# Causal results kept in rows by value up to the router, and the experts' low parts without GpSimd

### Which function is being tuned?

```python
# after the first layer, x is 2 x 2048 x 256
q, k, v = split(conv(layernorm(x) * ln1_w + ln1_b) @ attn_w)   # rope on q and k
p = softmax(where(causal, q @ k.T / 4, -1e30))
y = (p @ v) @ proj_w                                           # per head
x = x + y
h = layernorm(x) * ln2_w + ln2_b
e = argmax(h @ router_w)
gate, value = split(h @ expert_wv[e])                          # 256 -> 2 x 1024
x = x + (silu(gate) * value) @ expert_proj[e]
```

### Which lines change?

A causal result stays with one value to a partition. ScalarE copies it to OT as before; four transfers spread each head's sum of weights over 16 partitions of DEN; VectorE takes the reciprocal of the whole 128 x 512 tile, placed behind one of the score reductions; GpSimd multiplies; four transfers store the rows, seven steps later. The transposes are gone from the causal stage and from the head of the router, which loads the rows as the projection's stationary operand, the first batch during the causal stage into the memory of the values it no longer needs. The router's constants are loaded in the causal stage too. The negation of the maxima moves behind their transpose, and the copy into bf16 merges with the reduction. In the expert stage, five low parts are VectorE's; three are a sum in PSUM on TensorE (the weight times the identity, the high part times its negative) copied out by ScalarE; GpSimd has none. The first tile's products with high parts run before it waits for the low ones. The diff, cut to its core:

```diff
+class Results:
+
+
+
+
+
+    def __init__(self, nc, ctx, V, dram):
+        ph = Phase(nc, ctx, "Y")
+        self.N = B * NG * NC
+        self.CHUNKS = [2, 0, 3, 1]
+        self.dram = dram
+        self.OT = ph.right("OT", [P, 2, QC], FP32)
+        self.DEN = ph.right("DEN", [P, 2, QC], FP32)
+        self.YT = [V[:, NT * b:NT * (b + 1), :, :].rearrange("p n h w -> p (n h w)")[:, 0:CH * T].rearrange("p (c t) -> p c t", c=CH)
+                   for b in range(B)]
+        self.ready = ph.sem("ready")
+        self.den_free = ph.sem("den_free")
+        self.den_put = [ph.sem(f"den_put{i}") for i in range(2)]
+        self.inverted = ph.sem("inverted")
+        self.stored = [ph.sem(f"stored{i}") for i in range(2)]
+        self.loaded = [[ph.sem(f"loaded{b}{c}") for c in range(NC)] for b in range(B)]
+
+    def spread(self, sp, n):
...
+        sp.wait_ge(self.ready, n + 1)
+        sp.wait_ge(self.den_free, max(1, n))
+        for j in range(HG):
+            sp.dma_start(self.DEN[HD * j:HD * j + D, n % 2, :],
+                         self.OT[HD * j + D:HD * j + VW, n % 2, :].unsqueeze(1).broadcast_to([1, D, QC])).then_inc(self.den_put[n % 2], 16)
+
+    def invert(self, dve, n):
+        dve.wait_ge(self.den_put[n % 2], 64 * (n // 2 + 1))
+        dve.reciprocal(self.DEN[:, n % 2, :], self.DEN[:, n % 2, :]).then_inc(self.inverted, 1)
+
+    def scale(self, pool, n):
+        pool.wait_ge(self.inverted, n + 1)
+        pool.tensor_tensor(self.OT[:, n % 2, :], self.OT[:, n % 2, :], self.DEN[:, n % 2, :], ALU.mult).then_inc(self.den_free, 1)
+
+    def store(self, sp, n):
+        g, q = divmod(n, NC)
+        b, hg = divmod(g, NG)
+        c = self.CHUNKS[q]
+        half, r0 = divmod(hg * HG * D, P)
+        sp.wait_ge(self.den_free, n + 2)
+        for j in range(HG):
+            sp.dma_start(self.dram[b, half, r0 + D * j:r0 + D * (j + 1), c * QC:(c + 1) * QC],
+                         self.OT[HD * j:HD * j + D, n % 2, :]).then_inc(self.stored[n % 2], 16)
...
+    def wait_stored(self, sp, n):
+
+        for i in range(2):
+            sp.wait_ge(self.stored[i], 64 * ((n - i + 1) // 2))
+
+    def load(self, sp, b, f, c):
+        t = slice(c * QC, (c + 1) * QC)
+        sp.dma_start(self.YT[b][:, f, t], self.dram[b, f, :, t]).then_inc(self.loaded[b][c], 16)
...
+        inverses = {}
+        for s in range(NS * GG):
+            for g, q in results_of(s):
+                near = [item for d in range(2, PAST - 1) for item in beside(s + d) if item[0] == "scores"]
+                if near:
+                    inverses[min(near, key=lambda item: width(*PAIRS[item[2]][:3]))] = NC * g + q
...
+                for g, q in results_of(s):
+                    res.spread(sp, NC * g + q)
+                for g, q in results_of(s - PAST):
+                    res.store(sp, NC * g + q)
...
+            pool.memset(DEN[:, :, :], 1.0).then_inc(res.den_free, 1)
...
+            for n in range(res.N - 1):
+                res.scale(pool, n)
...
-                                act.wait_ge(m_got, place["results", (n - 2) // NC, (n - 2) % NC] + 1)
-                            act.activation(OT[:, n % 2, :], pO, ACT.Copy).then_inc(ot_ready, 1)
+                                act.wait_ge(res.stored[n % 2], 64 * (n // 2))
+                            act.activation(OT[:, n % 2, :], pO, ACT.Copy).then_inc(res.ready, 1)
...
-                link(dve.reduce_max(mm[:, :, :], mx[:, q % 2, :, :, 0:c + 1], AX.X))
-                dve.tensor_scalar(nmb[:, q % 2, :], mm[:, :, :].rearrange("p j i -> p (j i)"), -1.0, None, ALU.mult)\
-                   .then_inc(nm_ready, 1)
-                dve.wait_ge(nm_ready, q + 1)
+                dve.wait_ge(m_got, n_taken[n])
+                if q >= 2:
+                    dve.wait_ge(nmr_ready, q - 1)
+                dve.reduce_max(nmb[:, q % 2, :], mx[:, q % 2, :, :, 0:c + 1].rearrange("p j i k -> p (j i) k"), AX.X).then_inc(nm_ready, 1)
...
-                dve.tensor_copy(nmr[:, q % 2, :], pM[n % 2][:, 0, :].bitcast(BF16)[0:HG * TC, 0:P]).then_inc(nmr_ready, 1)
-                dve.wait_ge(nmr_ready, q + 1)
-                dve.sem_inc(m_got, 1)
-
-            def take_results(g, q, n):
-                q = NC * g + q
-                dve.wait_ge(m_put, n + 1)
-                x = pM[n % 2][:, 0, :].rearrange("p (i j w) -> p i j w", i=TC, j=HG)
-                link(dve.reciprocal(rden[:, :, :], x[:, :, :, D]))
-                if q >= NY:
-                    dve.wait_ge(y_stored[q % NY], 16 * (q // NY))
-                yo = YO[:, q % NY, :, :]
-                dve.tensor_tensor(yo.rearrange("p i (j d) -> p i j d", j=HG), x[:, :, :, 0:D],
-                                  rden[:, :, :].unsqueeze(3).broadcast_to([P, TC, HG, D]), ALU.mult).then_inc(y_ready, 1)
-                dve.wait_ge(y_ready, q + 1)
-                dve.sem_inc(m_got, 1)
+                dve.tensor_scalar(nmr[:, q % 2, :], pM[n % 2][:, 0, :].bitcast(BF16)[0:HG * TC, 0:P], -1.0, None, ALU.mult)\
+                   .then_inc(nmr_ready, 1)
...
+                if (kind, g, m) in inverses:
+                    res.invert(dve, inverses[kind, g, m])
+            for n in range(len(inverses), res.N - 1):
+                res.invert(dve, n)
...
+            rows_in(0)
+            rows_in(1)
+            res.wait_stored(sp, res.N - 1)
+            for f in range(CH):
+                res.load(sp, 1, f, 0)
+            res.store(sp, res.N - 1)
+            rows_in(2)
+            rows_in(3)
+            res.wait_stored(sp, res.N)
+            for c in range(1, NC):
+                for f in range(CH):
+                    res.load(sp, 1, f, c)
+                rows_in(NC + c - 1)
+            rows_in(NL - 1)
...
+            def project(n):
+                b, i = divmod(n, NT)
+                pe.wait_ge(res.loaded[b][i // TC], 16 * CH)
+                if n >= NP_:
+                    pe.wait_ge(y1_ready, n - NP_ + 1)
                 for c in range(CH):
-                    last = pe.transpose(pT[n % 2][:, c, :], YY[:, n, c * P:(c + 1) * P], mem.IDF[:, :])
-                last.then_inc(t_done, 1)
-
-            def project(n):
-                pe.wait_ge(T_ready, n + 1)
-                if n >= 2:
-                    pe.wait_ge(y1_ready, n - 1)
-                for c in range(CH):
-                    last = pe.matmul(pP[n % 2], yT[:, n % NR, c, :], PW[:, c, :], start=(c == 0), stop=(c == CH - 1))
+                    last = pe.matmul(pP[n % NP_], res.YT[b][:, c, i * P:(i + 1) * P], PW[:, c, :], start=(c == 0), stop=(c == CH - 1))
...
+        OWN = 5
+        Q = PART // QC
+        HIGHS = [5, 6, 0, 1, 7, 2, 3, 4]
+        pW = [PS[:, i, :] for i in (4, 5, 7)]
...
-            for i in range(POOL_PARTS):
-                pool.wait_ge(high_ready, i + 1)
-                pool.tensor_tensor(part(WL, i), part(WL32, i), part(WH32, i), ALU.subtract).then_inc(low_pool, 1)
...
+            def low_part(i):
+                for k in range(Q):
+                    m = Q * (i - OWN) + k
+                    act.wait_ge(low_done, m + 1)
+                    act.activation(part(WL, i)[:, k * QC:(k + 1) * QC], pW[m % 3], ACT.Copy).then_inc(low_copied, 1)
...
+            for i in HIGHS[0:4]:
+                high_part(i)
+            low_part(5)
+            high_part(HIGHS[4])
+            low_part(6)
+            for i in HIGHS[5:]:
+                high_part(i)
+            low_part(7)
...
+            dve.tensor_scalar(INEG[:, :], mem.IDF[:, :], -1.0, None, ALU.mult).then_inc(neg_ready, 1)
...
+            low_part(0)
+            low_part(1)
             xT_out(0)
             low(0)
+            for i in range(2, OWN):
+                low_part(i)
...
+                    pe.matmul(pW[m % 3], mem.IDF[:, :], part(WL32, i)[:, k * QC:(k + 1) * QC], start=True, stop=False)
+                    pe.matmul(pW[m % 3], INEG[:, :], part(WH, i)[:, k * QC:(k + 1) * QC], start=False, stop=True).then_inc(low_done, 1)
...
+            pe.wait_ge(neg_ready, 1)
+            low_part(5)
+            low_part(6)
             for n in range(N):
                 if n % (N // TC) == 0:
                     pe.wait_ge(one_hot, 3 + n // (N // TC))
                 last = pe.matmul(pI, PL1[:, n, :], TL1[:, n, :, :].rearrange("p a j -> p (a j)"), start=n == 0, stop=n == N - 1)
             last.then_inc(inv_done, 1)
+            low_part(7)
...
+                if j == 0:
+
+                    for k in range(2 * F // QC):
+                        for c in range(CH):
+                            product(c, k, xL, WH, start=c == 0, stop=False)
+                            product(c, k, xH, WH, start=False, stop=False)
+                    pe.wait_ge(low_ready, OWN)
+                    pe.wait_ge(low_copied, Q * (NPART - OWN))
                 for k in range(2 * F // QC):
                     if j and k == 0:
                         pe.wait_ge(silu_done, j)
                     if j and k == F // QC:
                         pe.wait_ge(u_ready, j)
```

(110 more changed lines are left out.)

137 lines of the change are left out of this document (44 added, 93 removed).

### Where does the old version spend its time?

The page is one execution under the profiler, slowest core; times in us unless marked ns, Lnnn a source line. Parts: engine busy times, 40 slices in busy tenths (PEclk is TensorE's granted clock), DMA queues, the critical chain, the costliest instruction groups (busy, mean ns, idle before and its releaser), DMA issues. The chain is left out here.

```text
span 1804.9 us, 39698 instructions
## 1 busy us (share of the span) xinstructions
PE 1611.2 (89%) x15771; PEld 1029.9 (57%) x15772; DVE 1188.2 (66%) x1737; ACT 938.5 (52%) x1833; POOL 183.9 (10%) x183
## 2 busy tenths in 40 slices
PE   5888768867999999999999999999978299999997
PEld 3555445544545555455555555555457188888886
DVE  4886679969778878788777888878137722223231
ACT  2453333420677777777767777677868222222221
POOL 1002022330000000000000000000023312121211
PEclk9999868985899999999999999999888599999999
DMA  4001011750233302011020201100065101111110
GB/s 145 2 3 48 3 48 47 197 206 5 67 105 92 87 14 69 5 58 27 18 65 8 57 25 33 53 5 8 4 217 212 73 27 44 33 44 36 44 36 22
DMA packets 79366, 103.42 MB, mean 57 GB/s; under 512 B 28017, under 2 KB 46065, under 8 KB 78674
## 3 DMA queue, kind: packets, MB, share of 16 engines
q1 hardware_dynamic: 73426, 86.45, 15.5%
q0 software_dynamic: 4608, 13.44, 2.5%
q10 hardware_dynamic: 1152, 0.99, 0.2%
HBM read 62.77 MB, written 38.14 MB: 56 GB/s over the span
## 5 line engine op out<-in xcount | busy, mean ns | idle before, releaser
L948 DVE TENSOR_REDUCE mxTB<-PS 128x2 f32<-128x1024 f32 (+3 forms) x640 | 665.4, 1064 | 159.9 <-PE PS L1017 81.0
L925 ACT ACTIVATE PRTB<-PS 128x512 f32<-128x512 f32 (+3 forms) x1280 | 610.2, 532 | 243.0 <-PE PS L1070 121.8
L1087 PE MATMUL PS<-PRTB,V 128*17 128x256 f32 (+4 forms) x4864 | 358.4, 367 | 1.4
L1017 PE MATMUL PS<-stk 48*128 48x512 f32 (+3 forms) x640 | 161.5, 497 | 29.4 <-DVE mxTB L948 20.5
L1543 DVE TENSOR_TENSOR uD<-sgD,PS 128x1024 f32<-128x1024 f32 x35 | 42.7, 1221 | 214.3 <-PE PS L1587 214.3
L1017 PE MATMUL PS<-stk1TB 48*128 48x512 f32 (+3 forms) x640 | 148.9, 462 | 10.1 <-DVE mxTB L948 10.1
L1087 PEld LDWEIGHTS PS<-PRTB,V 128*17 128x17 f32 x4864 | 81.6, 95 | 122.8 <-issue 80.1
L1060 PE MATMUL PS<-stk1TB 49*128 49x512 f32 (+3 forms) x640 | 146.4, 409 | 0.9 <-ACT PRTB L925 0.3
L1060 PE MATMUL PS<-stk 49*128 49x512 f32 (+3 forms) x640 | 142.6, 404 | 1.7 <-ACT PRTB L925 1.1
L1017 PEld LDWEIGHTS PS<-stk 48*128 48x128 f32 x640 | 65.8, 199 | 137.1 <-issue 74.3
L1017 PEld LDWEIGHTS PS<-stk1TB 48*128 48x128 f32 x640 | 59.9, 184 | 124.0 <-issue 77.6
(11 more groups left out here) (176 smaller groups left out, 2310.7 us busy)
## 6 DMA issues: line engine op xcount, KB each, us to landing
ptB_dram<-PBPB SPq DMA_DIRECT2D x8, 2048.0 KB, 7.6
stk<-ptB_dram SPq DMA_DIRECT2D x192, 64.0 KB, 2.3
stk1TB<-ptB_dram SPq DMA_DIRECT2D x192, 64.0 KB, 2.3
WV<-wv_dram SPq DMA_DIRECT2D x32, 256.0 KB, 3.2
hr_dram<-HRC SPq DMA_DIRECT2D x8, 1024.0 KB, 4.9
X<-x_dram SPq DMA_DIRECT2D x8, 512.0 KB, 9.1
x1d_dram<-X SPq DMA_DIRECT2D x8, 512.0 KB, 2.9
yB_dram<-YOTB SPq DMA_DIRECT2D x32, 128.0 KB, 1.9
```

The source lines that it names most:

```text
L925: act.activation(PR[:, n % NP, off:QC], pS[n % 3][:, off:QC], ACT.Exp).then_inc(e_done, 1)
L948: dve.reduce_max(mx[:, q % 2, 2 * p:2 * p + 2, i, k], pM[n % 2][:, :, 0:width(c, i, k)], AX.X).then_inc(m_got, 1)
L1017: last = pe.matmul(out[:, x, 0:w], stk[g % NPAR][r, 0, p, qt * P:(qt + 1) * P], stk[g % NPAR][r, 1, p, k * QC:k * QC + w], start=True, sto ...
L1087: last = pe.matmul(pO[HD * j:HD * j + VW, cols], V[:, NT * b + kt, HG * hg + j, :], PR[:, (E * s + j) % NP, cols], start=r in BEGIN, stop= ...
```

### How fast was the old version?

| what | value |
|---|---|
| median of 3 runs | 1810.63 us |
| the profiled execution's own time | 1806.85 us |
| its span | 1804.9 us |
| TensorE matmul busy | 1611.2 us (89%) |
| VectorE busy | 1188.2 us (66%) |
| ScalarE busy | 938.5 us (52%) |
| GpSimd busy | 183.9 us (10%) |

### What happened to the run time?

The edit cost 12.1% of the run time.

The change made the kernel slower: 2035.38 us (median of four runs, 2021.81 to 2076.94) against 1812.67 us before (median of four), a ratio of 1.121 with a 95% interval of 1.1132 to 1.1287. The forecast was 1781 us. The execution that was profiled took 2076.94 us (span 2075.1 us), the longest of the four; its granted clock of 0.784 stands against 0.798 to 0.812 in the others, so the trace shows the same loss as they have, somewhat larger.

A forecast was written before the change was run, and what follows sets the result against it. The causal stage, near 900 us with TensorE and VectorE almost balanced, was taken to bound the kernel. Causal 0, router -12 and expert start -18 us summed to -30 us: 1781 us, range 1755 to 1809.

The forecast's parts named there:

- the causal stage even: Causal stage: 95 us of reciprocals, about 30 us of transposes gone, 30 us of waits; booked even, plus or minus 20 us.
- The price of a reciprocal: Causal stage, VectorE: 5.7 ns an element, 3.1 us for each of 31 reciprocals over 512 elements, 95 us of work.
- TensorE waits for part of each, say 1 us: 30 us back: Causal stage: with only two pairs of banks, TensorE waits about 1 us per long reciprocal, costing 30 us.
- The strongest counter-case: Causal stage: each long reciprocal stalls TensorE for 2.5 us, 78 us against 30, ending near 1830 us; no separate chance given.
- The gain in the causal stage: Causal stage: 128 transposes of results leave TensorE, 21.4 us of matmul, about 30 us with their gaps.
- 5 at the start and 7 for the transposes: Router: 5 us from values and constants lying ready, 7 us from 64 transposes (13.9 us) leaving TensorE.
- The start of the expert stage: Expert start: four-column operations save about 8.5 us, the scan 3 us, fewer low parts on the chain 6.5 us; together 18 us.

### Why was the prediction wrong?

The main cause: the change puts a reciprocal over 128 x 512 on VectorE, 3.34 us each, into the stage in which VectorE frees the only two pairs of PSUM banks that TensorE can write the score products for the maxima to. TensorE stands idle for up to 2.3 us behind it, the granted clock then falls from 2.4 to 1.2 GHz, and behind the nine gaps of 1.8 to 2.3 us in the trace it stayed there for 17 to 102 us. Over 480 to 1260 us of the trace the clock was 0.99 before and 0.68 after. With ten matmuls of zeros in TensorE's wait, and every reciprocal kept, the clock was 0.98 and the kernel took 1842.96 us against the change's 2035.38 us; with the same matmuls placed elsewhere, some 16 us after the gap began, where TensorE did not wait, it took 2014.13 us; with the reciprocal cut to 16 of its 512 columns 1756.23 us, and with the long reciprocal alone added to the kernel before 2093.72 us (one run each, 1816.14 us before). The Trainium skill, page "TensorE: Matmul & The Clock Gate", Part 1, says that the default state is throttled and that a monitor sets the clock by how busy TensorE has recently been. These traces agree as to the falls and to the two levels; they do not explain by it why the clock stays low while TensorE reads 43.96 busy us of 44.

The forecast was 1781 us, 30 us less than before: the causal stage even, the router 12 us and the expert stage 18 us shorter. Point by point:

- **The price of a reciprocal was nearly right.** It was worked out as 3.1 us from 257 ns at 16 elements and 348 ns at 32; it measured 3.34 us. The step to 512 elements was the right one to take: (3342 - 348) / 480 = 6.24 ns an element, against the 5.7 ns forecast.

- **The step that failed: "TensorE waits for part of each, say 1 us: 30 us back."** It priced a stall as its own length, at a full clock. Its own length was already twice that: with short reciprocals the 31 chunks took 800.3 us, with long ones and TensorE's wait filled 863.1 us, so 62.8 us, 2.0 us a result (the filling matmuls' own time, 2.33 us each time in that trace, lies in it). The larger part, 192 us between the median of the kernel with the wait filled and the change's, was missing from the sum altogether: the tens of microseconds after the gap in which TensorE works at the lower clock.

- **The strongest counter-case named the right stall and stopped at it.** It let each reciprocal stall TensorE for 2.5 us, 78 us in all, and ended near 1830 us. The kernel with the wait filled, which pays for the hold but keeps its clock, took 1842.96 us, close to that. The profile before offered the rival that was left out: its clock was 0.99 in a stage in which TensorE's weight loads waited for VectorE 1.0 us at most, and low at the stage borders, where TensorE stood idle. At the border ahead of the causal stage it stood idle for 1.91 and then 8.85 us, the clock fell at 394.5 us, and it stayed low to 462.8 us, long after TensorE had work again, if with waits of up to 1.05 us. Two windows of the trace before (us, busy us and count of TensorE, its weight loads, VectorE, ScalarE and GpSimd; then clock, DMA share and GB/s):

```profile
392.00:403.00 11.00, 0.66 (x4) 0.42 (x4) 2.35 (x4) 1.23 (x3) 1.26 (x1) 0.61 0.64 240
403.00:462.00 59.00, 43.86 (x206) 26.69 (x207) 50.74 (x57) 7.71 (x13) 3.22 (x6) 0.50 0.07 19
```

- **The gain in the causal stage fits.** About 30 us were booked for the transposes that leave TensorE, with their gaps; with short reciprocals the 31 chunks took 27.3 us less than before. That is net of all else that changed in the stage; no run takes the transposes out alone.

- **The router was over-booked.** 12 us were forecast: 5 at the start and 7 for the transposes. It gained 3.0 us (73.2 to 70.2 us), and with short reciprocals 6.1 us (67.1 us). The first sum came 8.1 us after the last copy instead of 14.5 us, so the start was worth more than booked; it was given back to a last reciprocal of 3.33 us inside the router, to 11.0 us of waiting for the first layer's rows, and to stretches at the lower clock.

- **The start of the expert stage was right.** 18 us were forecast, 16.4 us came. The two operations on four columns fell from 4.32 and 4.45 us to 0.18 us once GpSimd subtracted nothing beside them. The Trainium skill, page "SBUF — State Buffer", section "SBUF: two separate sides", has GpSimd and a VectorE operation in a two-port mode, or with two inputs in SBUF, share a pair of ports under an exclusive lock, so that one blocks for the other's whole instruction. The trace before agrees: GpSimd's subtractions take 4.52 to 4.65 us, and the two stretched operations end within 0.04 us of the end of the second and of the third subtraction. In which mode they ran, no run shows. What fell short of the forecast: the last three low parts were meant to run beside the first products and ended later, and TensorE waited 2.62 us for them.

Without the 30 us for stalls the forecast's own terms add up to 60 us less. With short reciprocals, which leave out most of the division, the kernel took 1756.23 us in one run: 59.9 us less than the median before on that chip, and 50.6 us less than the profiled run before (1806.85 us). So the terms besides the stall came close in sum. How to get the division done without the gap was not tried beyond cutting each reciprocal into four pieces, which ended anywhere between 1825.68 and 2045.37 us.

What stays open: why the clock stays at the lower level so long while TensorE is occupied. A hint to what ends such a stretch is in the run with the ten matmuls of zeros away from the gaps: 19 of its 23 low stretches contain such a set, and each of these ended 1.5 to 4.6 us after the set began, while stretches in the change's trace ran on for up to 102 us. Whether the matmuls of zeros kept the clock in the wait by closing the gap or by being of full size was not separated. In the profiled runs of the change and of the kernel with the wait filled the clock also stayed low at the start of the causal stage until 510 and 518 us, ahead of any long reciprocal, where the kernel before had it full from 462 us; the first copy of a result came 18 and 20 us later than before. With short reciprocals it was full from 462 us, and with the long reciprocal alone in the kernel before from 463 us. No run tells why.

### What carries over to other kernels?

Where two engines hand buffers to each other and one of them is TensorE, price an instruction on the other engine by the longest gap that it opens for TensorE, not by its length or by the engine's spare share: a gap of 1.8 us cost this kernel far more than 1.8 us. Look at the granted clock of a stage before touching it; if it is full and the longest wait in it is short, a longer one can cost the stage its clock, as it did here. To tell a lost clock from lost time, give TensorE something to do in the gap and see whether the time comes back, and put the same work elsewhere as the control.

### What was not expected of the hardware?

- The lower clock outlasted its cause by far: a gap of 1.81 us was followed by 82 us at 1.2 GHz (543 to 625 us). In the kernel before, falls at 503, 722 and 940 us were over after about 3.4 us.
- Meaningless matmuls paid for themselves: with ten more matmuls behind 28 of the reciprocals, none of them used, the kernel took 192 us less than the change.
- The reciprocal cost 3342 ns for 512 elements a partition where a tensor by scalar operation of the same shape took 578 ns in the trace before. The Trainium skill, page "VectorE: DVE Perf Modes", section "First, the fixed hardware budget", says that a reciprocal is an iterated division with a repeat count of 8; the ratio here is 5.8, and no run ties the one to the other.
